# A two-layer RGCN with a GAT layer on one core: one-scan softmax, undivided attention weights, and bias operands read from PSUM

## The chip, the cores and the metric

The program runs on one core of one Trainium2 chip (trn2). The metric is the device time of one execution in microseconds, lower is better. The kernel before took 4598.44 us, the median of 3 executions (4593.52 to 4598.91).

## The reference

100,000 nodes with 128 features each, 50,000 edges, everything in float32. Three graph layers follow each other; the edge list is the same in all.

```python
h = jnp.maximum(_layernorm(x), 0.0)
# two RGCN layers on h: per edge h[src] @ W[layer][type], mean over (type, dst),
# summed over types, + h @ root + bias; relu between the layers
x = x + rgcn2(relu(rgcn1(h)))
h = jnp.maximum(_layernorm(x), 0.0)
# GAT, 4 heads of 32: row = src, col = dst
h = (h @ weight).reshape(N, H, F)
alpha = e_src[row] + e_dst[col]
alpha = jnp.where(alpha >= 0, alpha, 0.2 * alpha)
amax = jax.ops.segment_max(alpha, row, num_segments=N)
ex = jnp.exp(alpha - amax[row])
denom = jax.ops.segment_sum(ex, row, num_segments=N)
alpha = ex / (denom[row] + 1e-16)
out = jax.ops.segment_sum(alpha[:, :, None] * h[col], row, num_segments=N)
x = x + out.reshape(N, H * F) + bias
```

## The kernel before

The program is hand-scheduled: every engine runs a written-out order of steps, and semaphores join them. It has seven stages, one after the other, with a block end between them.

1. Edge keys and the sort by (type, destination), on DVE and ACT.
2. `dense_first`: 98 blocks of 1024 nodes, layer norm and product with the first root matrix; POOL gathers rows for the next stage meanwhile (`early_rows`, L969).
3. `rgcn_edges` for layer 0: 398 tiles of 128 edges in 100 blocks of `U = 4` tiles. POOL scatters each tile with an adding indirect DMA (L1305); SP holds a tile back where it could meet one in flight (L1295).
4. `dense_second`: 98 blocks; the product with the second root matrix, plus residual, plus bias. PE fills two PSUM banks per block, k = 0 and k = 1. The bias of bank 0 comes in by a matmul with ones (L1219); for bank 1 DVE adds `bias4` to the residual tile `rin` (L1172), and then adds bank and residual (L1175). Between these DVE runs pieces of the second sort (L259 to L269: sorting network on `K_c`, `V_c`), by source node. POOL gathers rows again.
5. `rgcn_edges` for layer 1: as stage 3, but instead of a norm DVE adds a bias to each gathered block (L1336, SBUF operand `bias_bc` broadcast), and ACT applies relu (L1367).
6. `gat_scores` and `gat_softmax`: 98 blocks (`GC`) of 4 tiles. POOL gathers 8 tiles of rows per block with indirect DMAs, both ends of every edge (L1451). DVE subtracts the GAT bias (L1483), takes norm statistics; ACT normalises (L951), PE turns and multiplies, and DVE keeps 16 raw scores per edge tile group (L1493). When all scores are there, `gat_softmax` turns them so that a node's edges lie along partitions and columns, and finds a maximum and a sum over each run of equal source nodes. `totals_vector` does such a total: 4 scans of 512 columns forward (L357), the run that crosses partitions handed over through PE (L360 to L377), 4 scans again with that carry (L379), then all of it once more backward. Then comes a reciprocal of all sums (L1582), a product (L1583), and the finished weights are turned back to `score` (L1586).
7. `gat_edges`: 98 blocks. DVE scales the gathered rows `gin` with the weights (`gs`, L1681), compares keys (`carry` L1687, `S` L1690), PE sums rows per source node (L1726, L1736), ACT copies the part that carries over to the next block (`last`, L1708), DVE adds the residual `own` (L1698), POOL scatters (L1658).

In stages 6 and 7 the order of an engine is a hardware loop (`pipeline`): 8 steps unrolled, then a loop over `j` in which index columns are picked by a register, so small copies to fixed tiles come first (`gidx` L1477 and L1478, `kcol` L1670, `co` L1671, `pidx` L1675). Stages 2 to 5 are written out (`unrolled`). In either, `(lag, stage)` means that block `k - lag` takes this stage in step `k`. Four buffers make a ring (`RING`); `two_before` waits for the block that last used one of two buffers.

## Time and profile before

| what | value |
|---|---|
| time before, median of 3 | 4598.44 us |
| the profiled execution: its time, its span | 4581.77 us, 4580.0 us |
| mean granted TensorE clock, share of full speed | 0.787 |
| POOL (GpSimd) busy | 3181.2 us, 69% |
| PE busy | 2938.1 us, 64% |
| DVE busy | 2666.7 us, 58% |
| ACT busy | 1715.8 us, 37% |
| indirect DMAs (software queue) | 177856 packets, 181.84 MB |

The span is the time from the first to the last instruction in the trace; the time of the execution is 1.8 us longer. The profiled execution is 16.7 us shorter than the median of the three others, so a sum made against it is carried to the median as a difference. Shares of busy time are means over seven stages with different limits; what an edit is worth is read in its own stage. The engine names are PE (TensorE), PEld (its weight loads), DVE (VectorE), ACT (ScalarE), POOL (GpSimd), SP (SyncE).

### The profile page before, as it was taken

How to read it: one execution, taken by the hardware profiler on the slowest of the kernel's cores; microseconds unless marked ns; L12 is line 12 of the kernel's file. 1: busy time of each engine (PE TensorE's matmuls, PEld its weight loads, DVE VectorE, ACT ScalarE, POOL GpSimd, SP SyncE). 2: the span in 40 equal slices, each digit the busy share in tenths (PEclk: the TensorE clock that was granted, in tenths of full speed). 3: DMA queues.
4: the chain of work that ended last, by engine and by line, in shares of the span. 5: the costliest groups of instructions: out<-in, count | busy, mean ns of one | idle time of the engine just before them, and what ended most of it. 6: DMA issues, size and time to landing. Idle time of an engine off the chain costs nothing. (4 is left out here: it accounts for less than half of the span.)

```text
span 4580.0 us, 65790 instructions
## 1 busy us (share of the span) xinstructions
PE 2938.1 (64%) x15479; PEld 2402.4 (52%) x15479; DVE 2666.7 (58%) x8661; ACT 1715.8 (37%) x3854; POOL 3181.2 (69%) x2785
## 2 busy tenths in 40 slices
PE   0136666766566388888665666277777777458876
PEld 0135665544444266666444444266666666347775
DVE  9987776644444298995333333144444444588886
ACT  3358887433333244442212222155455455200000
POOL 0046776888887777775888888777777777237776
PEclk9999898888888688889889888655555555579998
DMA  1037998444444499997334444333333333134443
GB/s 38 0 114 256 311 310 288 47 45 69 67 73 67 76 321 324 385 385 268 35 34 66 69 69 59 44 101 103 107 103 103 106 101 103 51 102 155 154 152 111
DMA packets 345411, 614.88 MB, mean 134 GB/s; under 512 B 63039, under 2 KB 168118, under 8 KB 344886
## 3 DMA queue, kind: packets, MB, share of 16 engines
q0 software_dynamic: 177856, 181.84, 21.8%
q1 hardware_dynamic: 135030, 345.64, 21.3%
q10 hardware_dynamic: 32256, 84.42, 5.3%
q8 instruction: 94, 1.54, 0.1%
q14 instruction: 175, 1.43, 0.1%
HBM read 344.53 MB, written 267.12 MB: 134 GB/s over the span
## 5 line engine op out<-in xcount | busy, mean ns | idle before, releaser
L1400 PE MATMUL ps<-e_Sw,e_hid 128*128 128x512 f32 (+3 forms) x1600 | 640.4, 557 | 483.7 <-ACT e_hid L1367 249.4
L1451 POOL DMA_INDIRECT s_xin<-out,s_gidx x784 | 753.7, 961 | 248.0 <-issue 221.0
L1400 PEld LDWEIGHTS ps<-e_Sw,e_hid 128*128 128x128 f32 x1600 | 364.8, 239 | 761.3 <-ACT e_hid L1367 273.4
L1305 POOL DMA_INDIRECT out<-e_msg,put_i x398 | 633.4, 1592 | 144.5 <-SPq L1295 75.8
L1305 POOL DMA_INDIRECT y_scratch<-e_msg,put_i x398 | 618.7, 1554 | 142.4 <-SPq L1295 92.0
L1341 DVE TENSOR_SCALAR e_Sw<-ps,key_a,w_a 128x512 f32<-128x512 f32 (+3 forms) x800 | 433.2, 604 | 461.0 <-PE ps L1392 460.7
L1658 POOL DMA_INDIRECT out<-g_msg,g_pidx x392 | 383.2, 978 | 250.8 <-DVE g_msg L1698 134.4
L1380 ACT ACTIVATE e_msg<-ps 128x512 f32<-128x512 f32 x200 | 119.4, 597 | 996.4 <-DMA out<-e_msg,put_i 566.1
L1483 DVE TENSOR_TENSOR s_hid<-s_xin,bias_bc 128x1024 f32<-128x1024 f32 x98 | 122.0, 1245 | 513.2 <-DMA s_xin<-out,s_gidx 513.2
L1527 PE MATMUL ps<-ident,s_hid 128*128 128x128 f32 x784 | 192.8, 428 | 281.6 <-ACT s_hid L951 281.6
L1535 PE MATMUL ps<-wg,s_hidT 128*128 128x128 f32 x784 | 305.4, 493 | 67.3 <-ACT s_hidT L1508 67.3
L969 POOL DMA_INDIRECT early<-in_x,gat_i x120 | 116.8, 974 | 307.7 <-issue 307.7
L951 ACT ACTIVATE s_hid<-s_hid,s_nbias,s_rstd 128x128 f32<-128x128 f32 x784 | 312.0, 480 | 46.2 <-DVE s_nbias L936 46.2
L969 POOL DMA_INDIRECT d_grow<-in_x,gat_i x268 | 253.1, 944 | 99.6 <-issue 80.5
L1726 PE MATMUL ps<-g_gs,g_S 128*128 128x128 f32 x1960 | 260.6, 292 | 84.2 <-DVE g_msg L1698 81.4
L951 ACT ACTIVATE d_hid<-d_xin,d_nbias,d_rstd 128x128 f32<-128x128 f32 x784 | 310.8, 479 | 0.0
L1527 PEld LDWEIGHTS ps<-ident,s_hid 128*128 128x128 f32 x784 | 153.7, 224 | 290.0 <-ACT s_hid L951 178.9
L1108 PE MATMUL ps<-root,d_hidT 128*128 128x128 f32 x1568 | 231.9, 309 | 101.8 <-DVE d_yo L1065 101.6
L1726 PEld LDWEIGHTS ps<-g_gs,g_S 128*128 128x128 f32 x1960 | 243.1, 203 | 99.5 <-issue 94.8
L969 POOL DMA_INDIRECT d_grow<-y_scratch,gat_i x236 | 240.3, 1018 | 77.3 <-issue 69.7
L1409 PE MATMUL ps<-W,e_CT 128*128 x1600 | 252.8, 308 | 47.6 <-issue 45.9
L1108 PEld LDWEIGHTS ps<-root,d_hidT 128*128 128x128 f32 x1568 | 213.7, 219 | 120.8 <-DVE d_yo L1065 120.5
(301 smaller groups left out, 6497.4 us busy)
## 6 DMA issues: line engine op xcount, KB each, us to landing
d_xin<-in_x SPq DMA_DIRECT2D x98, 512.0 KB, 5.6
y_scratch<-d_yo SPq DMA_DIRECT2D x98, 512.0 KB, 3.9
d_xin<-y_scratch SPq DMA_DIRECT2D x98, 512.0 KB, 8.4
d_rin<-in_x SPq DMA_DIRECT2D x98, 512.0 KB, 7.3
out<-d_yo ACTq DMA_DIRECT2D x98, 512.0 KB, 7.5
spool_scratch<-d_grow SPq DMA_DIRECT2D x126, 256.0 KB, 7.1
e_back<-spool_scratch ACTq DMA_DIRECT2D x126, 256.0 KB, 2.7
o_scratch<-s_xin SPq DMA_DIRECT2D x98, 256.0 KB, 2.1
```

Of the source, the lines that this page charges most:

```text
L951: last = nc.scalar.activation(hid[s][:, r, :], x[s][:, r, :], mybir.ActivationFunctionType.Relu, bias=nbias[s][:, r:r + 1], scale=rstd[s][ ...
L969: nc.gpsimd.indirect_dma_start(to[:, u, :], None, table, bass.IndirectOffsetOnAxis(ap=gat_i[:, t:t + 1], axis=0)).then_inc(done, 16)
L1108: mm = nc.tensor.matmul(bank[:, r * D:(r + 1) * D], hidT[s % 2][:, k * 4 + r, :], root, start=True, stop=True)
L1305: nc.gpsimd.indirect_dma_start(target, bass.IndirectOffsetOnAxis(ap=put_i[:, t:t + 1], axis=0), msg[b % RING][:, t % U, :], None, compute_ ...
L1341: eq = v.tensor_scalar(Sw[s % 2][:, u, u * P:GRP], ps[s % 2][:, u * P:GRP], key_a[:, t:t + 1], w_a[:, t:t + 1], ALU.is_equal, ALU.mult)
L1400: mm = nc.tensor.matmul(ps[2 + s % 2][:, u * P:GRP], hid[s % 2][:, u, :], Sw[s % 2][:, u, u * P:GRP], start=u == 0, stop=u == U - 1)
L1409: mm = nc.tensor.matmul(ps[4 + s % 2][:, u * P:(u + 1) * P], CT[s % 2][:, u, :], W[:, layer, bass.ds(rel[u] * D, D)], start=True, stop=True)
L1451: nc.gpsimd.indirect_dma_start(xin[s][:, side * U + u, :], None, rows, bass.IndirectOffsetOnAxis(ap=gidx[s][:, side, u:u + 1], axis=0)).th ...
L1527: t = nc.tensor.transpose(ps[2 * (s % 2) + k][:, u * P:(u + 1) * P], hid[s][:, k * U + u, :], ident[:, :])
L1535: nc.tensor.matmul(ps[4 + s % 2][:, u * D:(u + 1) * D], hidT[s % 2][:, u, :], wg[:, 0:D], start=True, stop=True)
L1658: nc.gpsimd.indirect_dma_start(target, bass.IndirectOffsetOnAxis(ap=pidx[s][:, u:u + 1], axis=0), msg[s][:, u, :], None).then_inc(put[s], 16)
L1726: mm = nc.tensor.matmul(ps[2 + s % 2][:, to * D:(to + 1) * D], S[s % 2][:, u, to * P:(to + 1) * P], gs[s % 2][:, u, :], start=to == 0, sto ...
```

## The change

Five things are done, in the order of the stages.

- In `dense_second` the bias of bank 1 is added in PSUM, in place, after the products of that bank have come, instead of to `rin` before them.
- In `rgcn_edges` the last block has two tiles without edges: they are no longer gathered (10 indirect DMAs ahead of the scatters, not 12, in each layer) but set to zero by DVE. In layer 1 the bias row is copied once into PSUM (`ps[6]`), and the addition reads it there.
- `gat_scores` and `gat_edges` are written out (`unrolled`), so that the index lists are read where they lie, as int32; the small copies are gone, and so are the two gathers and the one scatter of the tile without edges (391 tiles, not 392). The bias subtraction reads its bias from PSUM (`ps[7]`). The leaky slope is applied to each block's scores as they come (two small DVE instructions instead of one copy), and PE makes the scores of a block ahead of its `g` products.
- The softmax makes one scan per direction: the carry of other partitions comes in by one `scalar_tensor_tensor` with a mask that says which columns still belong to the partition's first (or last) run. The sum is made forward only. Masks are made ahead of the first gathered block. Weights stay undivided: `score` is the exponential, `den` the running sum, turned back separately.
- `gat_edges` scales three of four tiles on ACT, with 12 activations of 32 columns (one per tile and head), the fourth on DVE; DVE inverts the 16 sums of a block and multiplies the finished sums in PSUM (`divide`) ahead of the addition of `own`.

```diff
@@ dense_second
                     for k in range(2):
+                        dve.wait_ge(prod[s], 2 * j + k + 1)
                         if k == 1:
-                            v.tensor_tensor(rin[s][:, 4:8, :], rin[s][:, 4:8, :], bias4[:, :, :], ALU.add).then_inc(half_biased, 1)
+                            sums = ps[4 + 2 * (s % 2) + k][:, :].rearrange("p (r d) -> p r d", r=4)
+                            v.tensor_tensor(sums, sums, bias4[:, :, :], ALU.add).then_inc(half_biased, 1)
                             dve.wait_ge(half_biased, b + 1)
-                        dve.wait_ge(prod[s], 2 * j + k + 1)
@@ rgcn_edges
-                    for u in range(U):
-                        t = late[n] * U + u
+                    for t in range(late[n] * U, min((late[n] + 1) * U, TILES)):
+                        u = t % U
...
+                v.memset(xin[LR - 1][:, TILES % U:U, :], 0.0).then_inc(padded, 1)
+                dve.wait_ge(padded, 1)
+                if layer == 1:
+                    v.tensor_copy(ps[6][:, 0:D], bias_bc[:, 0, :]).then_inc(padded, 1)
+                    dve.wait_ge(padded, 2)
...
-                        v.tensor_tensor(of, of, bias_bc[:, 0:1, :].to_broadcast([P, U, D]), ALU.add).then_inc(biased, 1)
+                        v.tensor_tensor(of, of, ps[6][:, 0:D].rearrange("p (o d) -> p o d", o=1).to_broadcast([P, U, D]), ALU.add).then_inc(biased, 1)
@@ gat_scores
-                    v.tensor_tensor(hid[s][:, :, :], xin[s][:, :, :], bias_bc[:, 2:3, :].to_broadcast([P, U2, D]),
+                    v.tensor_tensor(hid[s][:, :, :], xin[s][:, :, :],
+                                    ps[7][:, 0:D].rearrange("p (o d) -> p o d", o=1).to_broadcast([P, U2, D]),
                                     ALU.subtract).then_inc(bias_off[s], 1)
...
-                pipeline(dve, GC, (0, gather_list), (2, stat), (4, keep))
+                v.tensor_copy(ps[7][:, 0:D], bias_bc[:, 2, :]).then_inc(sloped, 1)
+                softmax[3](dve)
+                dve.wait_ge(sloped, 1)
+                unrolled(GC, (0, stat), (1, keep))
                 softmax[0](dve)
@@ gat_softmax, the new vector part
+            for h in range(H):
+                dve.wait_ge(head_turned, h + 1)
+                last = v.tensor_tensor_scan(res[:, h, :], up_add[:, :], ps[h][0:PC, :], -NEG, ALU.add, ALU.max)
+            link(last)
+            carried(dve, 0, res, False, ALU.add, ALU.max, -NEG)
             for h in range(H):
+                last = v.scalar_tensor_tensor(out=res[:, h, :], in0=left_add[:, :], scalar=carry[:, 0, h:h + 1], in1=res[:, h, :],
+                                              op0=ALU.add, op1=ALU.max)
...
@@ gat_edges
                 def prepare(j, s, b):
-                    dve.wait_ge(slots[s], j + 1)
                     dve.wait_ge(loaded[s], 16 * (j + 1))
                     after(dve, *two_before(prod, j, s))
...
+                def divide(j, s, b):
+                    dve.wait_ge(last_ready[s], j + 1)
+                    dve.wait_ge(inverted, b + 1)
+                    v.tensor_tensor(ps[4 + s % 2][:, :].rearrange("p (u h f) -> p u h f", u=U, h=H),
+                                    ps[2 + s % 2][:, :].rearrange("p (u h f) -> p u h f", u=U, h=H),
+                                    rden[s][:, :, :].rearrange("p h (u o) -> p u h o", o=1).to_broadcast([P, U, H, F]),
+                                    ALU.mult).then_inc(divided, 1)
...
-                pipeline(dve, GC, (0, lists), (1, prepare), (2, rows), (3, finish))
+                unrolled(GC, (2, divide), (0, prepare), (2, finish))
...
+                def scale(j, s, b):
+                    act.wait_ge(loaded[s], 16 * (j + 1))
+                    after(act, *two_before(prod, j, s))
+                    for u in range(U - 1):
+                        t = b * U + u
+                        for h in range(H):
+                            done = nc.scalar.activation(gs[s % 2][:, u, h * F:(h + 1) * F], gin[s][:, u, h * F:(h + 1) * F],
+                                                        ACT.Copy, scale=share[:, h, t:t + 1])
+                    done.then_inc(scaled[s], 1)
...
-                pipeline(act, GC, (0, copies))
+                unrolled(GC, (0, scale), (1, copies))
```

Three places on DVE's queue show what moves; a row is line, operation, what it writes and reads, and the shape. In these listings a scan is printed as SCALAR_TENSOR_TENSOR, too. The first place is the softmax's first pass, before (the names with `sm_` are its tiles):

```order
L1567 COPY sm_a<-ps 98x512 x4
L1569 SCALAR_TENSOR_TENSOR sm_a<-sm_a 98x2048
L1571 COPY sm_b<-sm_a 98x2048
L350 TENSOR_SCALAR sm_tmp<-up_c 98x512
L357 SCALAR_TENSOR_TENSOR sm_res<-sm_tmp,sm_b 98x512 x4
L359 TENSOR_REDUCE sm_small<-up_c 98x1
L360 COPY sm_small<-sm_res 98x4
L362 COPY sm_small<-sm_small 98x4
L366 TENSOR_SCALAR sm_rows<-ps 4x98
L369 MEMSET sm_rows 4x128
L373 SCALAR_TENSOR_TENSOR sm_rows<-sm_rows,ps 4x97
L377 COPY sm_small<-ps 98x4
```

and now, up to the second carry:

```order
L1631 SCALAR_TENSOR_TENSOR sm_res<-sm_up_add,ps 98x512 x4
L1618 COPY sm_ends<-sm_res 98x4
L1623 SCALAR_TENSOR_TENSOR sm_row_in<-sm_row_through,ps 4x97
L1626 COPY sm_carry<-ps 98x4
L1635 SCALAR_TENSOR_TENSOR sm_res<-sm_left_add,sm_carry,sm_res 98x512 x4
L1639 SCALAR_TENSOR_TENSOR sm_low<-sm_down_add,sm_res 98x512 x4
L1618 COPY sm_ends<-sm_low 98x4
```

The scans stand at the head of the queue and read the turned scores in PSUM; the copies, the slope, a memset and a reduction are gone from between the scans.

The second place is one block of `gat_edges`, before:

```order
L1670 COPY g_kcol<-key_c 128x4
L1671 COPY g_co<-score 128x16
L1681 TENSOR_TENSOR g_gs<-g_gin,g_co 128x512
L1687 TENSOR_SCALAR g_carry<-ps,g_kcol,g_is_last 32x512
L1690 TENSOR_SCALAR g_S<-ps,g_kcol 128x512
L1690 TENSOR_SCALAR g_S<-ps,g_kcol 128x384
L1690 TENSOR_SCALAR g_S<-ps,g_kcol 128x256
L1690 TENSOR_SCALAR g_S<-ps,g_kcol 128x128
L1675 CAST g_pidx<-put_c 128x4
L1698 TENSOR_TENSOR g_msg<-ps,g_own 128x512
```

and now:

```order
L1774 TENSOR_TENSOR ps<-ps,g_rden 128x512
L1757 TENSOR_TENSOR g_gs<-g_gin,score 128x128
L1760 RECIPROCAL g_rden<-den 128x16
L1763 TENSOR_SCALAR g_carry<-ps,key_c,g_is_last 32x512
L1767 TENSOR_SCALAR g_S<-ps,key_c 128x512
L1767 TENSOR_SCALAR g_S<-ps,key_c 128x384
L1767 TENSOR_SCALAR g_S<-ps,key_c 128x256
L1767 TENSOR_SCALAR g_S<-ps,key_c 128x128
L1783 TENSOR_TENSOR g_msg<-ps,g_own 128x512
```

The division of block k - 2 stands ahead of the preparation of block k, its addition behind it; the scaling has shrunk to one tile of four, and three copies are gone.

The third place is a block of `dense_second` between sorting steps, before:

```order
L1175 TENSOR_TENSOR d_yo<-ps,d_rin 128x512
L1172 TENSOR_TENSOR d_rin<-d_rin,d_bias 128x512
L1175 TENSOR_TENSOR d_yo<-ps,d_rin 128x512
L263 TENSOR_TENSOR K_c<-K_c 128x64x4
L269 COPY_PREDICATED V_c<-l_m,l_other 128x512
```

and now:

```order
L1178 TENSOR_TENSOR d_yo<-ps,d_rin 128x512
L1176 TENSOR_TENSOR ps<-ps,d_bias 128x512
L1178 TENSOR_TENSOR d_yo<-ps,d_rin 128x512
L265 TENSOR_TENSOR K_c<-K_c 128x64x4
L271 COPY_PREDICATED V_c<-l_m,l_other 128x512
```

The order is the same; the middle instruction now reads and writes the PSUM bank, so the wait for that bank's products stands ahead of it and no longer behind it.

## Rows read from the trace of the kernel before

**Rows 1.** The page: busy time by engine (us, share, instructions).

```profile
PE 2938.1 (64%) x15479; PEld 2402.4 (52%) x15479; DVE 2666.7 (58%) x8661; ACT 1715.8 (37%) x3854; POOL 3181.2 (69%) x2785
```

**Rows 2.** Stretches: us, busy PE, PEld, DVE, ACT, POOL, clock, DMA share, GB/s.

```profile
1583.00:2137.00 554.00, 470.51 (x2675) 354.03 (x2675) 459.36 (x891) 208.33 (x346) 395.11 (x388) 0.88 0.96 353
...
3953.00:4047.00 94.00, 9.41 (x44) 6.66 (x44) 79.74 (x81) 3.79 (x3) 0.00 (x0) 0.50 0.01 3
...
4066.00:4569.00 503.00, 403.73 (x3063) 370.59 (x3062) 414.28 (x949) 25.93 (x96) 383.18 (x392) 0.94 0.45 148
```

**Rows 3.** Groups of POOL's instructions: count | busy, mean ns | idle before.

```profile
L1451 POOL DMA_INDIRECT s_xin<-out,s_gidx x784 | 753.7, 961 | 248.0 <-issue 221.0 <-DVE s_gidx L1478 27.0
L1305 POOL DMA_INDIRECT out<-e_msg,put_i x398 | 633.4, 1592 | 144.5 <-SPq L1295 75.8 <-issue 68.7
L1305 POOL DMA_INDIRECT y_scratch<-e_msg,put_i x398 | 618.7, 1554 | 142.4 <-SPq L1295 92.0 <-issue 50.5
L1658 POOL DMA_INDIRECT out<-g_msg,g_pidx x392 | 383.2, 978 | 250.8 <-DVE g_msg L1698 134.4 <-issue 115.8 <-DMA out<-g_msg,g_pidx 0.6
```

**Rows 4.** The same by tile: ns min/median/max, first and last start.

```profile
L1451 POOL DMA_INDIRECT s_xin<-out,s_gidx x784: 940/945/2000, 2942.4 to 3933.8; - x196
...
L1305 POOL DMA_INDIRECT out<-e_msg,put_i x398: 1552/1566/2143, 2155.4 to 2931.5; - x199
...
L1658 POOL DMA_INDIRECT out<-g_msg,g_pidx x392: 954/959/1395, 4066.4 to 4567.8; - x196
```

**Rows 5.** Timeline of stage 6's first blocks: start, us, instruction, idle before.

```profile
2953.61 1.23 DVE L1483 TENSOR_TENSOR s_hid<-s_xin,bias_bc 128x1024 f32<-128x1024 f32 x1 [11.86 <-DMA s_xin<-out,s_gidx]
2953.67 1.98 POOL L1451 DMA_INDIRECT s_xin<-out,s_gidx  x1 [0.30 <-issue]
```

**Rows 6.** Timeline: first message copied and last early gather, layers 0 and 1.

```profile
814.51 0.60 ACT L1380 ACTIVATE e_msg<-ps 128x512 f32<-128x512 f32 x1 [0.30 <-PE ps L1409]
...
816.67 1.63 POOL L1305 DMA_INDIRECT y_scratch<-e_msg,put_i  x1 [0.30 <-issue]
...
2150.57 0.60 ACT L1380 ACTIVATE e_msg<-ps 128x512 f32<-128x512 f32 x1 [0.29 <-PE ps L1409]
```

**Rows 7.** What L1175 waited for in all of `dense_second`: us, times.

```profile
  PE ps L1222: 66.7, 32
```

**Rows 8.** Timeline of the softmax.

```profile
3953.78 3.63 PE L1597 MATMUL ps<-ident,score 128*98 128x128 f32 x16 [0.78 <-ACT s_gout L1515]
3957.45 2.48 DVE L1567 COPY sm_a<-ps 98x512 f32<-98x512 f32 x4 [4.24 <-PE ps L1597]
3959.97 2.29 DVE L1569 SCALAR_TENSOR_TENSOR sm_a<-sm_a 98x2048 f32<-98x2048 f32 x1
...
3964.01 4.57 DVE L357 TENSOR_TENSOR_SCAN sm_res<-sm_tmp,sm_b 98x512 f32<-98x512 f32 x4
...
3969.34 0.17 DVE L360 COPY sm_small<-sm_res 98x4 f32<-98x4 f32 x1
...
3971.55 4.81 DVE L379 TENSOR_TENSOR_SCAN sm_res<-sm_tmp,sm_small,sm_b 98x512 f32<-98x512 f32 x4
...
4025.94 12.95 DVE L1582 RECIPROCAL sm_res<-sm_res 98x2048 f32<-98x2048 f32 x1
...
4044.19 2.91 DVE L1586 COPY score<-ps 128x392 f32<-128x392 f32 x4 [2.97 <-PE ps L1605]
```

**Rows 9.** Timeline of stage 7 on DVE: two additions in a row, 4.21 us apart.

```profile
4073.28 0.69 DVE L1698 TENSOR_TENSOR g_msg<-ps,g_own 128x512 f32<-128x512 f32 x1
...
4077.49 0.69 DVE L1698 TENSOR_TENSOR g_msg<-ps,g_own 128x512 f32<-128x512 f32 x1
```

**Rows 10.** ACT: norm rows and the copy of `last`, timeline; norm rows by tile.

```profile
3009.20 3.18 ACT L951 ACTIVATE s_hid<-s_hid,s_nbias,s_rstd 128x128 f32<-128x128 f32 x8 [0.47 <-DVE s_nbias L936]
...
4073.92 0.27 ACT L1708 ACTIVATE g_last<-ps 32x128 f32<-32x128 f32 x1 [3.98 <-PE ps L1736]
...
L951 ACT ACTIVATE s_hid<-s_hid,s_nbias,s_rstd x784: 477/478/495, 2958.1 to 3944.5; 128x128 f32<-128x128 f32 x196
```

More of the change, by code:

```diff
@@ L35 @@
 TC = GC * U
+TILES_C = -(-E // P)
 RING = 4
@@ new lines, in turn_masks, with carried @@
+        def turn_masks(pe):
+            pe.wait_ge(prepared, 1)
+            nc.tensor.transpose(ps[6][0:H, 0:PC], through[:, 0, :], ident[0:PC, 0:PC])
+            nc.tensor.transpose(ps[5][0:H, 0:PC], through[:, 1, :], ident[0:PC, 0:PC]).then_inc(prepared, 1)
+            pe.wait_ge(prepared, 3)
+        def carried(dve, n, of, back, op0, op1, neutral):
+            edge = slice(0, 1) if back else slice(FREE - 1, FREE)
+            v.tensor_copy(ends[:, n, :], of[:, :, edge].rearrange("p h o -> p (h o)")).then_inc(asked, 1)
+            dve.wait_ge(turned, 2 * n + 1)
+            way = slice(None, None, -1) if back else slice(None)
+            into = row_in[:, n, 0:PC - 1] if back else row_in[:, n, 1:PC]
+            rows = slice(1, PC) if back else slice(0, PC - 1)
+            v.tensor_tensor_scan(into[:, way], row_through[:, n, rows][:, way], ps[4][0:H, rows][:, way],
+                                 neutral, op0, op1).then_inc(asked, 1)
+            dve.wait_ge(turned, 2 * n + 2)
+            link(v.tensor_copy(carry[:, n, :], ps[5][0:PC, 0:H]))
@@ L1563, in vector @@
         def vector(dve):
-            link = chain_of(dve, step)
-            dve.wait_ge(turned, 1)
             for h in range(H):
-                cp = v.tensor_copy(a[:, h, :], ps[h][0:PC, :])
-            link(cp)
-            link(v.scalar_tensor_tensor(out=a[:, :, :], in0=a[:, :, :], scalar=SLOPE, in1=a[:, :, :],
-                                        op0=ALU.mult, op1=ALU.max))
-            link(v.tensor_copy(b[:, :, :], a[:, :, :]))
-            for _ in totals_vector(nc, dve, link, asked, turned, 1, ps, b[:, :, :], res[:, :, :], up, down,
-                                   tmp, small, rows, H, PC, True):
-                pass
@@ L1575, in vector @@
-            v.tensor_tensor(a[:, :, :], a[:, :, :], res[:, :, :], ALU.subtract).then_inc(shifted, 1)
-            dve.wait_ge(exped, 1)
-            link(v.tensor_copy(b[:, :, :], a[:, :, :]))
-            for _ in totals_vector(nc, dve, link, asked, turned, 5, ps, b[:, :, :], res[:, :, :], up, down,
-                                   tmp, small, rows, H, PC, False):
-                pass
-            link(v.tensor_scalar(res[:, :, :], res[:, :, :], TINY, None, ALU.add))
-            link(v.reciprocal(res[:, :, :], res[:, :, :]))
@@ L1583, in vector @@
-            v.tensor_tensor(a[:, :, :], a[:, :, :], res[:, :, :], ALU.mult).then_inc(asked, 1)
-            dve.wait_ge(turned, 10)
-            for h in range(H):
-                cp = v.tensor_copy(score[:, h, :].rearrange("q (p c) -> q c p", c=U),
-                                   ps[4 + h][:, 0:TC].rearrange("q (c p) -> q c p", c=U))
-            link(cp)
-        def scalar(act):
-            act.wait_ge(shifted, 1)
-            nc.scalar.activation(a[:, :, :], a[:, :, :], ACT.Exp).then_inc(exped, 1)
@@ new lines, in vector @@
+            link(last)
+            for h in range(H):
+                last = v.tensor_tensor_scan(low[:, h, ::-1], down_add[:, ::-1], res[:, h, ::-1], -NEG, ALU.add, ALU.max)
+            link(last)
+            carried(dve, 1, low, True, ALU.add, ALU.max, -NEG)
+            for h in range(H):
+                last = v.scalar_tensor_tensor(out=low[:, h, :], in0=right_add[:, :], scalar=carry[:, 1, h:h + 1], in1=low[:, h, :],
+                                              op0=ALU.add, op1=ALU.max)
@@ new lines, in vector @@
+            link(last)
+            for h in range(H):
+                v.tensor_tensor(p[:, h, :], ps[h][0:PC, :], low[:, h, :], ALU.subtract).then_inc(shifted, 1)
+            for h in range(H):
+                dve.wait_ge(exped, h + 1)
+                last = v.tensor_tensor_scan(res[:, h, :], up, p[:, h, :], 0.0, ALU.mult, ALU.add)
+            link(last)
+            carried(dve, 2, res, False, ALU.mult, ALU.add, 0.0)
+            for h in range(H):
+                v.scalar_tensor_tensor(out=res[:, h, :], in0=from_left[:, :], scalar=carry[:, 2, h:h + 1], in1=res[:, h, :],
+                                       op0=ALU.mult, op1=ALU.add).then_inc(summed, 1)
@@ new lines, in vector @@
+            for h in range(H):
+                dve.wait_ge(d_turned, h + 1)
+                v.tensor_scalar(den[:, h, :].rearrange("q (p c) -> q c p", c=U),
+                                ps[4 + h][:, 0:TC].rearrange("q (c p) -> q c p", c=U), TINY, None, ALU.add)
+        def scalar(act):
+            for h in range(H):
+                act.wait_ge(shifted, h + 1)
+                nc.scalar.activation(p[:, h, :], p[:, h, :], ACT.Exp).then_inc(exped, 1)
+            for h in range(H):
+                act.wait_ge(p_turned, h + 1)
+                nc.scalar.activation(score[:, h, :].rearrange("q (p c) -> q c p", c=U),
+                                     ps[h][:, 0:TC].rearrange("q (c p) -> q c p", c=U), ACT.Copy)
```

197 lines of the change are left out of this document (117 added, 80 removed).

## The prediction

> **What bounds the kernel now.** The page first: no engine fills the span, POOL is the busiest with 69% [rows 1]. So I cut the span into its stages with the view of busy time by stretch [rows 2] and asked in each which engine never pauses. For POOL the groups of its instructions answer that [rows 3]: in the scores (L1451) and in `gat_edges` (L1658) its idle time is almost all "issue", about 0.30 us between two indirect DMAs, plus one first wait. 784 gathers of 0.961 us with 0.30 between them [rows 5] are 989 us, and they run from 2942.4 to 3933.8 [rows 4]. 392 scatters of 0.978 with the same gap are 501 us, and they run from 4066.4 to 4567.8. In the edge stages POOL scatters without pause too, except where SP holds a tile back. So four stages go at the pace of POOL's indirect DMAs, and what DVE, PE or ACT save there is worth nothing as such. `dense_second` is different: DMA engines busy 0.96 of its 554 us, DVE 459 us [rows 2]. In the softmax POOL does nothing and DVE is busy 79.74 of 94 us: there each DVE instruction counts.
>
> **What slows POOL.** Its rows by tile show more than a constant. The median gather of the scores takes 945 ns, the longest 2000, the mean 961 [rows 3, 4]. The timeline shows one such: it starts 0.06 us behind the bias subtraction L1483, which has two SBUF inputs and takes 1.23 us, and itself takes 1.98 [rows 5]. Layer 1's scatters have a mean of 1592 ns and layer 0's 1554, and the stages differ in that layer 1 adds the bias from SBUF. The Trainium skill (SBUF — State Buffer, "Who interferes with whom") says that a VectorE instruction with two SBUF inputs contends with a GpSimd instruction that reads SBUF, and that one with at most one SBUF input does not. The same section infers that descriptor generation needs the write interface, so that `tensor_tensor` would not stall it; by that the terms "port" below would be zero. The long gather speaks for the first sentence, against the second.
>
> **The change, stage by stage** (minus is shorter).
>
> *Edges, layer 0.* Two gathers less ahead of the scatters are 2.5 us of POOL (2 × 1.25). But the first message is copied only at 814.51 + 0.60 = 815.1, and DVE now starts with a memset and a wait, 0.3 us by the small instructions around it. The first scatter starts at 816.67 now and could at 815.45 then: −1.2.
>
> *Dense_second.* Same instructions, same shapes, but the bias addition waits for bank 1. DVE sat idle ahead of L1175 32 times, 66.7 us in all [rows 7]; only in blocks where it waits for PE at all can the addition no longer hide in the wait. One addition of this shape is 0.69 us (as L1698, [rows 9]), so the bound is 32 × 0.69 = 22 us; from below it is nothing. I take +3, near the lower end, because those are blocks in which DVE had time to spare, and the DMA engines, not DVE, set the pace there. That DVE writes PSUM is nowhere in this trace; from below it costs nothing (reading PSUM costs nothing: four 98x512 copies out of PSUM in 2.48 us, 0.62 each, [rows 8]), from above as much again as an addition of 0.69. Here and in `divide` I take nothing.
>
> *Edges, layer 1.* The first message was there at 2151.2 [rows 6] and POOL came at 2155.4, so both gathers count: −2.5. Port: from (1592 − 1566) × 398 = 10.3 us, mean against its own median, to (1592 − 1554) × 398 = 15.1, against layer 0. I take −12.7.
>
> *Scores.* Two gathers less: −2.5. No index copies ahead of the first gather: −0.4. Port: (961 − 945) × 784 = −12.5. New on DVE are the masks, some 15 instructions and two scans of 512 columns, 5 to 6 us by their neighbours in the softmax; DVE waited 11.86 us for the first block [rows 5], which hides them. But they read and write SBUF while POOL makes its first gathers, and may lengthen a few: +1 (0 to 3). Sum −14.4.
>
> *Softmax.* Before, PE began to turn the scores at 3953.78 and DVE ended with the last copy at 4044.19 + 2.91 = 4047.1 [rows 8]. PE's last product ends at 3953.0 as before (scores first, `g` products behind them, so DVE's slope hides); the first head is turned a quarter of 3.63 us later, at about 3954.0. Then:
> three scan passes of four heads, each 4.57 as L357: 13.7;
> three hand-overs: before 2.21 from L360 to the next scan (3969.34 to 3971.55); without the memset, the mask and a copy 1.6 each: 4.8;
> carry additions for two passes, 98x512 each: L1569 is four such in 2.29, split into four with a pointer operand 2.5: 5.0;
> subtraction per head: as the four copies, 2.5;
> the end: four additions 2.5, and behind them `den` in four pieces as L1586, 2.9, 0.1 between: 5.5.
> In all 31.5, so it ends at 3985.5: −61.6, of which 12.95 was the one reciprocal of 2048 columns and the rest the second scans, the backward sum and whole-tile passes of 2.29. Exponentials and the turns of `score` lie beside DVE's scans. Bounds: 0.57 to 0.75 for an addition and 0 to 0.06 more per scan with a PSUM operand give ±3.
>
> *Gat_edges.* POOL: one scatter less, −1.3. Port: (978 − 959) × 392 = 7.4 us, from the scaling L1681 with two SBUF inputs; a quarter of it stays on DVE: −5.5. DVE per block: before, two additions follow each other in 4.21 us at the start, where DVE sets the pace [rows 9]. Out go three small copies (each at most the 0.17 of L360 in [rows 8], partly overlapped: 0.2 together) and three quarters of the scaling (0.5), in come the division (0.6), the reciprocal (12.95 / 2048 = 6.3 ns a column, 16 columns 0.1 on top of some 0.15) and a hand-over (0.1): 4.4. PE's work is the same, 403.73 us for 98 blocks, 4.1 each. POOL needs 4 × (0.959 + 0.30) = 5.04. ACT gets 12 activations with a pointer scale. Row L951 has eight of 128 columns, with two pointers, in 3.18: 0.39 each. From below, the plain copy of 128 columns is 0.27 [rows 10]; a few overlap. I take 0.25, 3.0 for twelve, 3.3 with `last`; from above 12 × 0.39 + 0.27 = 4.95, still under 5.04. The Trainium skill (ScalarE: Activation LUTs, "What ACT_TABLE_LOAD costs") gives 186 ns plus 0.833 per column plus 93 per pointer, 93 of it overlapped; by that the twelve are 2.6 us, an estimate. So POOL stays the bound. The first scatter comes 0.6 later, since division and scaling lie ahead of it. Sum −6.2.
>
> **Sum.** −1.2 + 3 − 15.2 − 14.4 − 61.6 − 6.2 = −95.6. The profiled execution would go from 4581.8 to 4486; the runs, whose median is 16.7 above it, to **4503 us**.
>
> **Rivals.**
> - *Port free of effect.* If the delay comes from any DVE access, not from the second SBUF input, 12.7 + 12.5 + 5.5 = 31 us stay: 4534. For it: if L1483 lengthened one gather in each of 98 blocks by its 1 us, the mean would be about 1070, not 961; so most that meet it are not long. Against: layer 0, with as much DVE work that reads PSUM, has none.
> - *ACT becomes the bound of `gat_edges`.* `copies` of block k − 1 stands behind `scale` of block k, and the next block's carried sums wait for it. Past 5.04 us per block each 0.1 costs 9.8 us. With 0.39 each, 0.27 and waits of 0.3 between the engines it is 5.25: +20, 4523.
> - *The same, and slower than before.* If small activations don't overlap at all and each takes the 478 ns that L951 takes by tile [rows 10], twelve take 5.74, with `last` and its waits 6.3: 98 × 1.26 = +124 us, 4627. It decides from 5.04 + 95.6 / 98 = 6.02 us per block on. The spacing 0.39 of L951 speaks against it.
> - *DVE becomes it.* If writing PSUM doubles an instruction, `divide` makes 5.1 of 4.4, just above POOL's pace, and `dense_second` pays up to 98 × 0.7 = 69 us where DVE works without pause: about 4570. No row excludes it; PSUM reads cost nothing.
> - *The change does not do what it says* in one part: none found; every wait named has its instruction in the order.
>
> **How the numbers follow.** Forecast 0.70, port 0.09, ACT 0.09, ACT slow 0.02, DVE 0.05, others 0.05 (a wait not seen, either way within 30 us). The forecast's own range is 4491 to 4517: ±3 softmax, −3 to +20 `dense_second` (its upper part unlikely), ±3 ports, and what executions differ by. Taking in the first two rivals it is 4486 to 4535. A measurement tells about 0.2%, 9 us, from no change; only the slow rivals come near: faster 0.96, within 0.01, slower 0.03.
>
> **What would show it.** Right: 782 gathers and 398 layer-1 scatters with a maximum near their median; DVE from first scan to last `den` piece 31 to 32 us; 391 scatters 1.26 us apart, ACT 3 to 3.5 us busy per block; `dense_second` 554 to 558 us. Wrong: long scatters still there; `S` or `scaled` as what PE waits for in `gat_edges`; POOL idle ahead of L1658's successor for `msg` in every block; a PSUM-writing addition well over 0.69 us.

## The result, and the profile after

The changed kernel takes 4481.97 us (median of 4 executions, 4478.85 to 4490.84). The kernel before, timed beside it, takes 4597.3 (4 executions, 4593.52 to 4598.91). The ratio is 0.9753, 95% interval 0.9737 to 0.977. The forecast of 4503 had the sign and every stage about right, but the result lies 21 us below it, 9 us below the forecast's own range (4491 to 4517) and 4 us below the one that takes in the first two rivals (4486 to 4535). The profiled execution took 4478.85 us, where the forecast's own sum said 4486.

First the page of the changed kernel: the span and the busy times, which answer to [rows 1].

```profile
span 4477.1 us, 64640 instructions
PE 2948.6 (66%) x15491; PEld 2395.0 (53%) x15491; DVE 2613.8 (58%) x8444; ACT 1979.4 (44%) x5037; POOL 3136.2 (70%) x2778
```

ACT has 264 us more than in [rows 1], DVE 53 less, POOL 45 less. None of that says where the 103 us between the two spans (4580.0 and 4477.1) went; the stretches do. These are the same three as in [rows 2], with the same columns.

```profile
1578.00:2140.00 562.00, 476.15 (x2675) 358.67 (x2675) 461.94 (x891) 209.35 (x346) 388.83 (x388) 0.86 0.96 348
...
3918.00:3972.00 54.00, 23.81 (x138) 21.03 (x137) 40.25 (x69) 16.69 (x54) 0.28 (x1) 0.59 0.16 55
3972.00:4465.00 493.00, 404.75 (x3053) 370.53 (x3051) 418.03 (x856) 276.77 (x1232) 374.19 (x390) 0.93 0.45 152
```

The softmax is where most of it is: 81 DVE instructions in 79.74 us before, 69 in 40.25 now, the first blocks of `gat_edges` among them. `gat_edges` is 8 us shorter although nothing fills it more: POOL still sets its pace. POOL's indirect DMAs by tile answer to [rows 4].

```profile
L1309 POOL DMA_INDIRECT out<-e_msg,put_i x398: 1552/1566/1624, 2155.4 to 2915.8; - x199
L1461 POOL DMA_INDIRECT s_xin<-out,gat_c x391: 940/945/1208, 2926.4 to 3898.8; - x196
L1461 POOL DMA_INDIRECT s_xin<-out,own_c x391: 940/945/957, 2931.9 to 3902.6; - x196
L1745 POOL DMA_INDIRECT out<-g_msg,put_c x391: 954/959/1092, 3971.7 to 4465.0; - x196
```

The medians are those of [rows 4] to the nanosecond. What is gone are the maxima: 2143, 2000 and 1395 before, 1624, 1208 and 1092 now. The timeline shows the meeting of [rows 5] again, a bias subtraction with a gather 0.05 us behind it:

```profile
2948.11 1.22 DVE L1487 TENSOR_TENSOR s_hid<-s_xin,ps 128x1024 f32<-128x1024 f32 x1 [5.49 <-DMA s_xin<-out,own_c]
2948.16 0.94 POOL L1461 DMA_INDIRECT s_xin<-out,gat_c  x1 [0.30 <-issue]
```

The same instruction takes 1.22 us for 1.23, but reads `ps` where it read `bias_bc`, and the gather takes 0.94 in place of 1.98.

The softmax in the timeline, beside [rows 8]:

```profile
3918.54 3.44 PE L1673 MATMUL ps<-ident,score 128*98 128x128 f32 x16
3919.46 4.55 DVE L1631 TENSOR_TENSOR_SCAN sm_res<-sm_up_add,ps 98x512 f32<-98x512 f32 x4 [1.34 <-PE ps L1673]
3924.05 0.17 DVE L1618 COPY sm_ends<-sm_res 98x4 f32<-98x4 f32 x1
3924.65 0.34 DVE L1623 TENSOR_TENSOR_SCAN sm_row_in<-sm_row_through,ps 4x97 f32<-4x97 f32 x1 [0.43 <-PE ps L1688]
3925.29 0.16 DVE L1626 COPY sm_carry<-ps 98x4 f32<-98x4 f32 x1 [0.30 <-PE ps L1690]
3925.49 2.74 DVE L1635 SCALAR_TENSOR_TENSOR sm_res<-sm_left_add,sm_carry,sm_res 98x512 f32<-98x512 f32 x4
...
3937.10 2.48 DVE L1647 TENSOR_TENSOR sm_p<-ps,sm_low 98x512 f32<-98x512 f32 x4
...
3948.21 2.92 DVE L1658 TENSOR_SCALAR den<-ps 128x392 f32<-128x392 f32 x4
```

From the first scan to the last piece of `den` DVE takes 3948.21 + 2.92 − 3919.46 = 31.67 us; the forecast said 31.5. A hand-over is 1.44 (3925.49 − 3924.05) for 1.6, four additions 2.74 for 2.5.

### The profile page after: what moved, and what is told of

The parts are those of the page before. It is cut to its first block and busy times, and to the rows that moved or that the text cites. A ratio compares the mean times of both kernels' runs of the same rounds, so it can differ in the third digit from the quotient of the medians.

```text
span 4477.1 us, 64640 instructions
## 1 busy us (share of the span) xinstructions
PE 2948.6 (66%) x15491; PEld 2395.0 (53%) x15491; DVE 2613.8 (58%) x8444; ACT 1979.4 (44%) x5037; POOL 3136.2 (70%) x2778
## 5 line engine op out<-in xcount | busy, mean ns | idle before, releaser
L1309 POOL DMA_INDIRECT out<-e_msg,put_i x398 | 621.3, 1561 | 141.4 <-SPq L1299 76.6
L1745 POOL DMA_INDIRECT out<-g_msg,put_c x391 | 375.4, 960 | 187.0 <-issue 113.0
L1461 POOL DMA_INDIRECT s_xin<-out,gat_c x391 | 369.8, 946 | 127.9 <-issue 118.8
L1461 POOL DMA_INDIRECT s_xin<-out,own_c x391 | 369.3, 945 | 119.1 <-issue 119.1
L1487 DVE TENSOR_TENSOR s_hid<-s_xin,ps 128x1024 f32<-128x1024 f32 x98 | 119.7, 1221 | 496.7 <-DMA s_xin<-out,own_c 496.7
```

The lines of the kernel that those rows point to most:

```text
L1309: nc.gpsimd.indirect_dma_start(target, bass.IndirectOffsetOnAxis(ap=put_i[:, t:t + 1], axis=0), msg[b % RING][:, t % U, :], None, compute_ ...
L1461: nc.gpsimd.indirect_dma_start(xin[s][:, side * U + t % U, :], None, rows, bass.IndirectOffsetOnAxis(ap=nodes[:, t:t + 1], axis=0)).then_i ...
L1487: v.tensor_tensor(hid[s][:, :, :], xin[s][:, :, :], ps[7][:, 0:D].rearrange("p (o d) -> p o d", o=1).to_broadcast([P, U2, D]), ALU.subtrac ...
L1745: nc.gpsimd.indirect_dma_start(target, bass.IndirectOffsetOnAxis(ap=put_c[:, t:t + 1], axis=0), msg[s][:, t % U, :], None).then_inc(put[s] ...
```

## The experiments

There were twelve runs. Differences below about 9 us are read from the stages, not from single times.

**The pair again.** The kernel before in one profiled execution, and the changed kernel in five executions.

> The kernel before once more, for a second trace. Theory A (the profiled execution of before was a short one, by some 16 us, in its dense stages, where the DMA engines are nearly full): scores, layer-1 scatters and softmax have the same lengths as in the first trace within 2 us each (991.4, 776.0, 132.6 us), and dense_first and dense_second together are 10 to 16 us longer than 529.5 + 553.1. Theory B (the cost of the shared port varies between executions, because few gathers happen to start behind a bias subtraction): the score gathers take more than 991.4 us, with more than 14 long ones, by up to 15 us, and the dense stages are the same within 3 us.

> The changed kernel once more, with five rounds for its own ratio and a second trace. Both theories: ratio 0.975, and score gathers 976, layer-1 scatters 760, softmax part 69, last scatters 493 us, each within 1 us. Theory A: dense_first and dense_second differ from the first trace (524.4 and 561.2) by several us. Theory B: they don't.

Measured: the kernel before 4578.99 in the profiled execution and 4582.9 in the median of nine (4571.25 to 4590.62); the changed kernel 4491.02 (4479.76 to 4493.91), ratio 0.9795, interval 0.9777 to 0.9814. The gain is 92 us here, not 115, and the changed kernel has the level of its first four executions to 9 us. It is the kernel before that came out lower. Neither theory on it came true: its dense stages are 1.5 us longer than in the first trace, not 10 to 16, and its score gathers are 987.2 us, shorter than 991.4 and not longer. Of what was expected of the changed kernel the ratio missed (0.975), and layer 1's scatters took 764.0 us for 760; score gathers, softmax part and last scatters came to 975.4, 69.1 and 493.3. `dense_first` moved from 524.4 to 529.6 us although its code is the same, so 5 us of such scatter lie in one stage.

**The bias of `dense_second` back in SBUF.** From here on edits are shown against the changed kernel.

```diff
-                        dve.wait_ge(prod[s], 2 * j + k + 1)
                         if k == 1:
-                            sums = ps[4 + 2 * (s % 2) + k][:, :].rearrange("p (r d) -> p r d", r=4)
-                            v.tensor_tensor(sums, sums, bias4[:, :, :], ALU.add).then_inc(half_biased, 1)
+                            v.tensor_tensor(rin[s][:, 4:8, :], rin[s][:, 4:8, :], bias4[:, :, :], ALU.add).then_inc(half_biased, 1)
                             dve.wait_ge(half_biased, b + 1)
+                        dve.wait_ge(prod[s], 2 * j + k + 1)
```

> The changed kernel, with the bias addition of dense_second back on the residual tile, ahead of the wait for bank 1. Theory C (the addition in PSUM costs what dense_second is longer by in the two traces, 8 us): 6 to 9 us faster than the changed kernel, dense_second near 553. Rival D (that is the scatter between executions, the edit costs the 3 us that I forecast or nothing): within 4 us of the changed kernel.

Measured: 4488.04 (4481.07 to 4493.55), ratio 0.9794, beside 0.9795 for the changed kernel. The two additions by tile, first of the changed kernel, then of this one:

```profile
L1176 DVE TENSOR_TENSOR ps<-ps,d_bias x98: 677/689/700, 1595.9 to 2134.3; 128x512 f32<-128x512 f32 x98
```

```profile
L1174 DVE TENSOR_TENSOR d_rin<-d_rin,d_bias x98: 670/681/714, 1600.4 to 2132.0; 128x512 f32<-128x512 f32 x98
```

So writing PSUM instead of SBUF costs 8 ns, not a second 0.69 us. The addition waited for PE 8 times, 6.9 us together in the changed kernel:

```profile
  PE ps L1225: 6.9, 8
```

The bound of 22 us from [rows 7] was far off. The stage took 561.2 us in that profile, but 559.4, 553.4 and 557.0 in three later ones of its kind, 553.0 here, and 552.8 to 556.6 in six of the kernel before. The means, 557.7 and 554.4, differ by 3.3, which is less than the 7.8 between the four of the changed kernel; the timed executions tell no difference.

**The biases of layer 1's edges and of the scores from SBUF.**

```diff
-                        v.tensor_tensor(of, of, ps[6][:, 0:D].rearrange("p (o d) -> p o d", o=1).to_broadcast([P, U, D]), ALU.add).then_inc(biased, 1)
+                        v.tensor_tensor(of, of, bias_bc[:, 0:1, :].to_broadcast([P, U, D]), ALU.add).then_inc(biased, 1)
...
-                                    ps[7][:, 0:D].rearrange("p (o d) -> p o d", o=1).to_broadcast([P, U2, D]),
+                                    bias_bc[:, 2:3, :].to_broadcast([P, U2, D]),
```

> The changed kernel, with the biases of layer 1 and of the scores read from SBUF again. Port theory: the long scatters and gathers come back: layer-1 scatters 15 us longer (775), score gathers 10 to 25 longer (986 to 1000), in all 25 to 40 us slower than the changed kernel. Rival (any access of DVE delays a gather, or the gain came from the written-out order): no difference beyond 5 us.

Measured: 4520.67 (4518.38 to 4524.56), ratio 0.9867, interval 0.9849 to 0.9886: 30 us above the changed kernel timed beside it. Layer 1's scatters take 775.4 us and the score gathers 995.2, both as the port theory expected. The long ones are back, by tile:

```profile
L1309 POOL DMA_INDIRECT out<-e_msg,put_i x398: 1552/1567/2117, 2160.4 to 2935.8; - x199
L1461 POOL DMA_INDIRECT s_xin<-out,gat_c x391: 940/945/1998, 2946.6 to 3938.0; - x196
```

And in the timeline, a subtraction just ahead of a gather and one just behind:

```profile
3008.23 1.22 DVE L1487 TENSOR_TENSOR s_hid<-s_xin,bias_bc 128x1024 f32<-128x1024 f32 x1 [5.07 <-DMA s_xin<-out,own_c]
3008.29 1.99 POOL L1461 DMA_INDIRECT s_xin<-out,gat_c  x1 [0.30 <-issue]
...
3019.33 0.95 POOL L1461 DMA_INDIRECT s_xin<-out,gat_c  x1 [0.30 <-issue]
3019.39 1.22 DVE L1487 TENSOR_TENSOR s_hid<-s_xin,bias_bc 128x1024 f32<-128x1024 f32 x1 [6.40 <-DMA s_xin<-out,own_c]
```

The operand alone makes a gather long: started 0.06 us behind the subtraction it takes 1.04 us more, started 0.06 ahead of it nothing more. But it is not simply a matter of which starts first. A third pair of the same profile:

```profile
3170.82 1.28 DVE L1487 TENSOR_TENSOR s_hid<-s_xin,bias_bc 128x1024 f32<-128x1024 f32 x1 [6.31 <-DMA s_xin<-out,own_c]
3170.85 0.94 POOL L1461 DMA_INDIRECT s_xin<-out,gat_c  x1 [0.30 <-issue]
```

Here the gather starts 0.03 us behind the subtraction and keeps its 0.94, and the subtraction takes 1.28 in place of 1.22.

The seven traces with the bias in SBUF, this one and six of the kernel before, agree without exception. All 63 gathers that started 0.05 to 0.95 us into a subtraction were long, none of 115 that started less than 0.04 us into it was, and between 0.04 and 0.05 it was 23 of 33. Each long one ended 0.81 to 0.82 us after the subtraction did, which is what a gather of 0.94 has left 0.12 us after its start. And 102 subtractions that started 0.12 to 0.9 us into a gather changed neither: the longest of these gathers took 0.954 us.

So the two exclude each other only around the gather's first 0.12 us: whichever comes second there waits, the subtraction for up to 0.08 us, the gather for all that is left of the subtraction. With the bias in PSUM, 121 gathers started 0.05 to 0.95 us into a subtraction in the four traces of the changed kernel (one of them with PE's old order), and none was long.

That settles what the rival "port free of effect" leant on, that one long gather per block would show in the mean: of 98 subtractions 25 made a gather long here, 18.9 us together, and in six traces of the kernel before 7 to 14 did, 4.9 to 13.5 us.

**A plain copy beside the gathers.** An unused copy of `xin` is added ahead of each subtraction of the scores.

```diff
+                    v.tensor_copy(probe[:, :, :], xin[s][:, :, :])
                     v.tensor_tensor(hid[s][:, :, :], xin[s][:, :, :],
```

> The changed kernel, with a copy of each gathered block (128x1024, SBUF to SBUF, into a tile that nothing reads) on DVE ahead of its bias subtraction, 98 copies in DVE's idle time. If a plain one-input copy holds up a gather like the two-input subtraction did: 10 to 30 long gathers, score gathers 5 to 25 us over 976. If it holds up more of them, since it uses both ports for one input and for its output: up to 98 long ones, up to 60 us more. If only a second input matters: 976, none long beyond the three behind the masks.

Measured: 4506.93 in one execution. In its timeline:

```profile
3038.97 0.69 DVE L1488 COPY s_probe<-s_xin 128x1024 f32<-128x1024 f32 x1 [4.56 <-DMA s_xin<-out,own_c]
3039.02 1.47 POOL L1462 DMA_INDIRECT s_xin<-out,gat_c  x1 [0.30 <-issue]
3039.58 1.21 DVE L1489 TENSOR_TENSOR s_hid<-s_xin,ps 128x1024 f32<-128x1024 f32 x1
3040.79 0.94 POOL L1462 DMA_INDIRECT s_xin<-out,gat_c  x1 [0.30 <-issue]
```

This copy reads one operand, from SBUF, and still holds the gather for 0.5 us; 30 of 98 did, 14.2 us together, and the gathers took 990.9 us for about 976. So "two SBUF inputs" is a sufficient condition, not the whole one. Behind the copies 67 gathers started 0.05 to 0.95 us into a subtraction that reads PSUM, and none was long, which again excludes "any DVE access". The Trainium skill (SBUF — State Buffer, "Who interferes with whom") exempts instructions with at most one SBUF input only outside the modes that use two ports, a condition that the prediction left out, and lists copies among those that can enter such a mode; the copy's 0.69 us for 1024 columns, against 1.21 for the subtraction, agrees with that. Three copies started more than 0.3 us after a gather had. One lengthened it (0.39 us into it, 1.20 us for 0.94), one became longer itself (0.53 us into it, 0.93 us for 0.69), the third, at 0.82, did neither; none of the 102 subtractions above showed anything of the kind.

**ACT's twelve activations made twice**, the extra ones into an unused tile:

```diff
                         for h in range(H):
+                            nc.scalar.activation(idle[s][:, u, h * F:(h + 1) * F], gin[s][:, u, h * F:(h + 1) * F],
+                                                 ACT.Copy, scale=share[:, h, t:t + 1])
```

> The changed kernel, with each of ACT's 12 small activations per block of gat_edges made twice, once into a tile that nothing reads: 24 of 0.22 us are 5.3, with the copy of last 5.6 and a wait of 0.1 to 0.4 between the engines 5.7 to 6.0 us per block against POOL's 5.04. Rival ACT theory (each 0.1 us past POOL's pace costs 9.8 us): the last scatters take 560 to 590 us, not 493. If ACT's work were hidden elsewhere in the block: below 520.

Measured: 4538.94 in one execution; the scatters of `gat_edges` take 542.3 us for 493.3, 5.55 per block. Two blocks on ACT, timeline:

```profile
4200.13 0.27 ACT L1806 ACTIVATE g_last<-ps 32x128 f32<-32x128 f32 x1
4200.18 0.96 POOL L1746 DMA_INDIRECT out<-g_msg,put_c  x1 [0.80 <-DVE g_msg L1784]
...
4205.65 0.27 ACT L1806 ACTIVATE g_last<-ps 32x128 f32<-32x128 f32 x1
4205.69 0.96 POOL L1746 DMA_INDIRECT out<-g_msg,put_c  x1 [0.76 <-DVE g_msg L1784]
```

POOL, which in the changed kernel issues such scatters at its own pace of 0.30 us between two, here waits 0.8 us for the first message of most blocks (81 waits, 0.8 us each). ACT is the bound: a block takes 24 × 0.212 us, 0.12 more until the copy of `last` can start and 0.29 for that copy, 5.50 in all and 5.52 in the median; in 27 of 98 blocks ACT waits for PE as well, 11.2 us in all. The mechanism of the rival is real, its added waits of 0.3 in every block are not. My expectation was too high for the same reason. With twelve, in the changed kernel, ACT has 5.04 − 2.65 − 0.27 = 2.12 us of a block to spare; twelve more take 2.64, and the 0.52 beyond that room is what a block grew by (0.51).

**The kernel before three more times**, each once in a profile, on the two chips of the runs above and below, to see what differs between its own executions.

> The kernel before, third trace. Two traces of it took 4581.8 and 4579.0 us, while 13 unprofiled runs lie between 4571 and 4599. Theory A (the scatter comes from the two dense stages): these move by 5 us or more against 529.5 and 553 to 555, and the other stages by less than 3. Theory B (it comes from how many gathers start behind a two-input bias subtraction): score gathers move with the number of long ones, about 1 us each (14 long and 991.4 us, 10 long and 987.2 us so far).

> The kernel before, fourth trace; as for the third. By theory B a trace with 20 long gathers has 997 us of score gathers.

> The kernel before, fifth trace. Four traces gave 4572.8 to 4581.8 us, and what moved among them were the score gathers (982.5 to 991.4), the layer-1 scatters (770.9 to 776.0) and dense_second (552.8 to 555.4). If this execution is a long one (4590 or more, as all four runs beside the first result were), the stage that is longer than these shows where 16 us of base come from; I expect dense_first or dense_second (DMA engines nearly full). If it is a short one again, that stays open.

Measured: 4578.06, 4572.75 and 4583.15. What moves most is the score gathers: 986.1, 982.5 and 990.3 us, with 12, 7 and 14 gathers made long by a subtraction, which cost 8.4, 4.9 and 12.6 us; without these the stage takes 977.6 to 977.7 us in each. So Theory B holds for this stage. Layer 1's scatters took 773.7, 770.9 and 773.7, but stages without such meetings move as much: `dense_second` 552.8, 555.4 and 556.6, layer 0's scatters 759.7, 761.7 and 758.8. No execution was a long one.

**The changed kernel a third time, and PE's products in the old order.** The second kernel makes each tile's `g` product ahead of its two score products, as before.

```diff
+                        mm = nc.tensor.matmul(ps[4 + s % 2][:, u * D:(u + 1) * D], hidT[s % 2][:, u, :], wg[:, 0:D], start=True, stop=True)
+                        if u == U - 1:
+                            mm.then_inc(prod[s], 1)
                         nc.tensor.matmul(ps[6][:, slot], hidT[s % 2][:, u, :], wg[:, D:D + H],
...
-                    for u in range(U):
-                        mm = nc.tensor.matmul(ps[4 + s % 2][:, u * D:(u + 1) * D], hidT[s % 2][:, u, :], wg[:, 0:D], start=True, stop=True)
-                    mm.then_inc(prod[s], 1)
```

> The changed kernel, for a third ratio. Two calls gave 0.9753 and 0.9795. If the difference between them is a matter of the chip or the time and not of the kernels, this one lies anywhere between 0.973 and 0.982, with before between 4575 and 4600; if the first result was the odd one, 0.979 to 0.980 with before near 4580.

> The changed kernel, with PE's products in the order of before (g, then the two score products, tile by tile), so that the last score comes with the last product. From the last bias subtraction to the first turn of the softmax the traces show 16.5 us before and 13.2 to 15.8 after. Theory E (making the scores first lets PE start the turns earlier and at a higher granted clock): back to 16 to 16.5 us, and 1 to 3 us slower in all. Rival F (the granted clock at that place varies between executions whatever the order): between 13.2 and 16.5, no measurable difference.

Measured: the changed kernel 4483.29 (4475.39 to 4491.69), ratio 0.9787, interval 0.9773 to 0.98; the old order 4484.71 (4482.33 to 4490.51), ratio 0.9793, interval 0.9779 to 0.9806. The order is worth nothing that shows. From the last gather to the first scatter of `gat_edges` both took 72.5 and 72.4 us, the changed kernel's first two profiles 69.1. The difference lies ahead of the softmax: from the last bias subtraction to the first turn 13.2 and 13.3 us in those two, 15.8 in the third profile of the changed kernel and 16.2 in that of the old order, while DVE's part behind it takes 31.7 to 31.8 in all four. The view of busy time by stretch shows what differs (columns as in [rows 2], the granted clock third from the end). First the last eight microseconds before the turns, which begin at 3918.54, in the first profile of the changed kernel:

```profile
3911.00:3915.00 4.00, 4.00 (x19) 3.65 (x18) 0.35 (x2) 3.12 (x8) 0.00 (x0) 0.50 0.16 60
3915.00:3919.00 4.00, 3.31 (x28) 3.24 (x28) 0.34 (x2) 1.35 (x3) 0.00 (x0) 0.93 0.19 71
```

and in its third profile, where they begin at 3926.38, the three stretches up to them:

```profile
3915.00:3919.00 4.00, 4.00 (x20) 4.00 (x20) 0.35 (x3) 3.67 (x9) 0.00 (x0) 0.50 0.00 1
3919.00:3923.00 4.00, 3.31 (x16) 2.91 (x15) 0.00 (x0) 1.68 (x3) 0.00 (x0) 0.50 0.33 124
3923.00:3927.00 4.00, 4.00 (x19) 3.98 (x20) 0.34 (x2) 0.38 (x1) 0.00 (x0) 0.50 0.02 7
```

The clock left 0.50 (1.2 GHz) for full speed (2.4 GHz) early in the second stretch of the one, whose mean is 0.93, and not in the other, though PE had been busy for all of a stretch of 4 us ahead in both. It is the same kernel, so it is not the order's doing, and of the two theories F holds.

**The kernel before on a fourth chip.**

> The kernel before once more, on another chip, profiled and timed in five rounds against itself: is there an execution as long as the first four (4593.5 to 4598.9), and what is longer in it? Theory 'long gathers': how many of POOL's gathers and scatters start just behind an instruction with two SBUF inputs differs by execution; the scores' gathers took 982 to 991 us with 7 to 15 long ones so far, and an execution of 4595 us would need about 15 us more there and in the edge stage of layer 1 than the profiled one of 4581.8. Theory 'it belongs to the chip': then all executions here lie together, either at 4571 to 4591 like the 24 later ones, or near 4596, and the stages of dense work (dense_first 530, dense_second 554), where the DMA engines set the pace, would be longer. If all lie at 4571 to 4591 the level of the first four stays open, and the profiled level is the usual one. Ratio within 0.998 to 1.002.

Measured: 4579.37 (4569.59 to 4583.4, 11 executions) and, the same kernel beside it, 4577.12 (4569.42 to 4586.07, 15 executions). Of 49 executions after the first four none reached 4593.5; the two highest are 4588.74 and 4590.62. The profiled execution, 4581.13, has 12 long gathers behind subtractions and 989.4 us of score gathers.

## Why the prediction was right in its stages and wrong in its number

The stages, cut at POOL's first and last indirect DMA of each kind, in us: the mean of six traces of the kernel before, of four of the changed kernel (three, and the one with the old order, whose stages are the same), and the forecast.

| stage | before | after | difference | forecast |
|---|---|---|---|---|
| lead to the first scatter, layer 0 | 15.0 | 13.9 | −1.1 | −1.2 |
| `dense_second` | 554.4 | 557.7 | +3.3 | +3 |
| lead, layer 1 | 15.2 | 12.9 | −2.3 | −2.5 |
| scatters, layer 1 | 773.7 | 763.0 | −10.7 | −12.7 |
| first gather of the scores, and gathers | 998.6 | 986.5 | −12.1 | −14.4 |
| last gather to first scatter of `gat_edges` | 132.5 | 70.8 | −61.7 | −61.0 |
| its scatters | 501.5 | 493.3 | −8.2 | −6.8 |

They sum to −92.8 against −95.6; the stages that the change leaves alone differ by −2.5 more, within what they do between executions. Nine timed executions of before against five of after gave 4582.9 − 4491.0 = 91.9 us on one chip and 4582.1 − 4483.3 = 98.8 on another. The sum was right. The 115 us of the first result have not come again.

**The failed step** is the last one: "the profiled execution would go from 4581.8 to 4486; the runs, whose median is 16.7 above it, to 4503 us". The 16.7 us belonged to the first executions of the kernel before and did not carry over to the changed kernel: its own profiled execution took 4478.85 and its median is 4481.97, 3 us apart. I treated an offset between three executions and one as a constant of the kernel. With 4486 as it stood the forecast would have been 4 us off the median, and 2 us off the mean of the four profiled executions (4484.1). What made the first four executions 4593.5 to 4598.9 long stays open: 49 later ones on four chips took 4569 to 4591, and no trace of a long one exists; the chip of the first four is not on record, so it may have been the chip's doing. More meetings of gathers with subtractions could do a part, since the changed kernel, which has none, didn't show the offset: the 25 of the kernel with SBUF biases cost 18.9 us, 9 more than the mean of the six traces of before (10.0), where some 14 to 20 us are to be explained. That is argued, not shown.

**Port.** Right in kind, and shown by the one-operand edit. In size the forecast read one trace, whose 13 long gathers behind subtractions cost 13.5 us; in six traces they cost 4.9 to 13.5, 10.0 on average, and layer 1's long scatters (over 1.7 us) 7.4 to 11.4, 9.8 on average, hence −10.7 and −12.1 for −12.7 and −14.4. The bound of 15.1 against layer 0 did not belong to the port: the median scatter of layer 1 is 1566 ns in the changed kernel, too, against layer 0's 1554. The masks do lengthen the first gathers, two of them by 0.26 and 0.14 us where the forecast had +1:

```profile
2926.98 1.23 DVE L1595 TENSOR_TENSOR_SCAN sm_from_left<-up_c,sm_none 98x512 f32<-98x512 f32 x1
2927.78 1.21 POOL L1461 DMA_INDIRECT s_xin<-out,gat_c  x1 [0.30 <-issue]
```

The prediction set two sentences of the Trainium skill (SBUF — State Buffer, "Who interferes with whom") against each other. Row 3008.29 against row 2948.16 bears out the one on two SBUF inputs. The inference that `tensor_tensor` does not stall descriptor generation is not refuted by it: the 102 subtractions that started 0.12 to 0.9 us into a gather left it as it was. What did not follow is the prediction's step from there to port terms of zero, by which the time would have been some 30 us longer: something in a gather's first 0.12 us does collide. What that is, the reading of its index list for instance, no run shows.

**Softmax.** Right. The additions with a pointer operand were 0.24 dearer per pass, the hand-overs 0.16 cheaper each. That the mean comes within 1 us of the forecast is partly luck: the way from the last gather to the turns depends on PE's clock (16.0 us in two traces, 18.6 and 19.0 in the others), and the forecast let them begin some 19 us behind that gather.

**`gat_edges`.** POOL stayed the bound. After of [rows 9], two additions in a row, and what lies between:

```profile
3970.18 0.68 DVE L1783 TENSOR_TENSOR g_msg<-ps,g_own 128x512 f32<-128x512 f32 x1
...
3970.88 0.70 DVE L1774 TENSOR_TENSOR ps<-ps,g_rden 128x512 f32<-128x512 f32 x1
...
3974.64 0.68 DVE L1783 TENSOR_TENSOR g_msg<-ps,g_own 128x512 f32<-128x512 f32 x1
...
3974.82 2.65 ACT L1797 ACTIVATE g_gs<-g_gin,score 128x32 f32<-128x32 f32 x12
```

DVE's block is 4.46 us (4.4 forecast), ACT's twelve activations 2.65 (3.0 forecast). The 2.6 worked out from the Trainium skill's figures (ScalarE: Activation LUTs, "What ACT_TABLE_LOAD costs") was nearer than my value between two rows of wider activations. The port term was a little small: 6 to 9 scatters over 1.0 us remain, which cost 0.5 to 0.8 us, for 40 to 51 and 5.4 to 8.3 us before, where the forecast left a quarter.

**Rivals.** "Port free of effect" and "any DVE access" are excluded by the two port experiments; "ACT becomes the bound" by 2.65 + 0.27 of 5.04 us; the slow ACT by a spacing of 0.21; "DVE becomes it" by 689 ns against 681, and 0.70 us for the division.

## What to carry to other kernels

Where an engine issues its work without pause at a constant median, look at its maxima: a VectorE instruction that reads two SBUF operands, or a wide fp32 copy within SBUF, holds an indirect DMA that starts more than 0.04 us behind it and before its last 0.1 us or so, and where there are two operands, putting one in PSUM takes that away at no cost in duration (1.22 to 1.23 us either way). Make a forecast against one level and leave it there: an offset of a third of a per cent between three executions and the profiled one is no property of the kernel until more executions say so. And where a cost is a matter of two engines meeting, count it over several traces, for one is a draw.

## What the runs showed of the hardware that was not expected

- A VectorE copy with a single SBUF input, 128 × 1024 fp32 in 0.69 us, held up a gather in 30 of 98 blocks, in 28 of them by some 0.5 us.
- A gather and a subtraction with two SBUF inputs exclude each other only around the gather's first 0.12 us: started 0.06 us into the subtraction the gather takes 1.99 us, started 0.03 us into it 0.94 with a subtraction of 1.28 for 1.22, and with the subtraction 0.12 to 0.9 us behind it both take what they take alone (102 of 102).
- VectorE adding into PSUM in place takes 689 ns where the same addition in SBUF takes 681.
- TensorE's granted clock in the last 4 us before the softmax's turns was 0.93 in one execution of the changed kernel and 0.50 in another, worth 3 us.
- ScalarE with 24 pointer-scaled activations of 32 columns per block runs them 0.21 us apart without a gap, and `gat_edges` then goes at 5.55 us per block, 5.52 of them ScalarE's own.
